# A macaron transformer block on eight cores: four LN1 tiles turned by TensorE, DRAM tensors in blocks of 512 columns, K, Q and V weights in paced pieces

### What is the reference?

```python
def _layernorm(x, axis=-1, eps=1e-5):
    m = jnp.mean(x, axis=axis, keepdims=True)
    v = jnp.var(x, axis=axis, keepdims=True)
    return (x - m) / jnp.sqrt(v + eps)

def _coupling_net(h, ...):             # widths 1024 -> 1024 -> 512 -> 256 -> 1, exact GELU
    h = _gelu(h @ w1 + b1); h = _gelu(h @ w2 + b2); h = _gelu(h @ w3 + b3)
    return jax.nn.sigmoid(h @ w4 + b4)

def _L0_ffn_ref(x, ...):
    gf = _global_net(x.mean(axis=1, keepdims=True), ...)     # 1024 -> 512 -> 256 -> 1
    out = x
    for _ in range(3):
        tf = _coupling_net(out, ...)
        combined = 0.7 * gf + 0.3 * tf
        coupling = 0.1 + adaptive_range * (combined - 0.5) * 2.0
        out = out + coupling * _twist(out)   # quarters a,b,c,d -> c,-d,-a,b
    return out

def _L0_attn_ref(x, ...):                    # 16 heads of 64, LoRA of rank 8 on QKV and projection
    q, k, v = split(_lora_linear(x, W_qkv, b_qkv, A_qkv, B_qkv))
    out = softmax(q @ k.T * 64 ** -0.5) @ v
    return _lora_linear(out, W_proj, b_proj, A_proj, B_proj)

x = x + 0.5 * _L0_ffn_ref(_layernorm(x), ...)     # x: (8, 2048, 1024) f32
x = x + _L0_attn_ref(_layernorm(x), ...)
x = x + 0.5 * _L0_ffn_ref(_layernorm(x), ...)     # the same FFN weights
```

### Which lines change?

The first four LN1 tiles are no longer turned by a transposing DMA: TensorE multiplies the tile's eight 128x128 blocks with an identity into PSUM ("tp") and ScalarE copies the 1024 columns to `XT` ("xe"); GpSimd makes the identity. Later tiles and all GELU outputs go by transposing DMA as before. Large DRAM tensors (x, x1, x2, y, biases, most weights) are laid out as blocks of 128 rows and 512 columns, so that a contiguous piece is 2 KB where it was 4, 8 or 16 KB; the bytes are the same. The four pieces each of the K and Q weights are released one by one after certain layer-2 products ("f1l2") and not all at one point; the V weights also wait for the last net's `hT`. In the fill of the tail, four K and Q products move from turn 8 to turn 9, and the selector products of blocks 0 and 1 are issued among later products: those of block 0 among the V products of block 1, those of block 1 among the K products of block 2. On ScalarE, the normalisation of tiles 12 and 13 moves ahead of net (2, 0). Some semaphores are merged.

```diff
     for b in (0, 1):
         for i in range(8):
             yield "mv", b, i
-            if i == 1:
-                yield "selk", b
-            if i == 5:
-                yield "selq", b
+            if b and i in (1, 5):
+                yield ("selk" if i == 1 else "selq"), 0
     for b in (2, 3):
         yield "low", b
         for p in range(CH):
             yield "mk", b, p
+            if b == 2 and p in (2, 6):
+                yield ("selk" if p == 2 else "selq"), 1
         for p in range(CH):
...

 OUT = {x: i for i, x in enumerate(x for x in mid_order() if x[0] in ("mk", "mq", "mv"))}
 HEAD = list(mid_head())
...

 def tensor_order(f):
     if f == "f1":
-        yield from uv(0, 0, 1, 2, 3, 4, 5, 6, 7)
...

 def scalar_order(f):
     if f == "f1":
-        yield from [("ap", 0), ("ap", 1), ("g", 0, 0, 0), ("g", 0, 0, 1), ("v", 0, 0), ("ap", 2), ("ap", 3), ("v", 0, 1)]
+        yield from [("ap", 0), ("xe", 0), ("ap", 1), ("xe", 1), ("g", 0, 0, 0), ("g", 0, 0, 1), ("v", 0, 0), ("ap", 2),
+                    ("ap", 3), ("v", 0, 1), ("xe", 2), ("xe", 3)]
         yield from net(0, 0)
         yield from [("g", 1, 0, 0), ("ap", 4), ("ap", 5), ("g", 1, 0, 1), ("v", 1, 0), ("ap", 6), ("ap", 7), ("v", 1, 1)]
         yield from net(1, 0)
         yield from [("ap", 8), ("g", 2, 0, 0), ("ap", 9), ("g", 2, 0, 1), ("ap", 10), ("v", 2, 0), ("ap", 11),
                     ("v", 2, 1)]
-        yield from net(2, 0)
-        yield from [*(("ap", t) for t in range(12, 16)), ("gc",), ("g", 0, 1, 0), ("g", 0, 1, 1)]
+        yield from [("ap", 12), ("ap", 13), *net(2, 0), ("ap", 14), ("ap", 15), ("gc",), ("g", 0, 1, 0), ("g", 0, 1, 1)]
         yield from net(0, 1)
...

 def sync_order(f):
     if f == "f1":
-        yield from [("xt", 0), ("xt", 1), ("h", 0, 0, 0), ("h", 0, 0, 1), ("xt", 2), ("xt", 3), ("h", 1, 0, 0),
...
-    xs = din("xs", [NT, 128, D])
+    xs = din("xs", [NT, 2, 128, 512])
...
+    Wqk = din("Wqk", [8, 4, 128, 512])
+    Wva = din("Wva", [2, 8, 128, 512])
...
-    cw1 = din("cw1", [2, 128, 4 * D])
...
+    cw1 = din("cw1", [2, 8, 128, 512])
...
+    def rows(dram):
+
+        return dram.rearrange("b p f -> p b f")
+
+    def cut(sb):
+        return sb.rearrange("p (b f) -> p b f", f=512)
...
+    NTP = 4
+
+    def wait_xt(eng, t, stage):
+
+        if stage == "f1" and t < NTP:
+            eng.wait_ge(sem("xe"), t + 1)
+        else:
+            eng.wait_ge(sem("xT%d" % t), 16 * (LNO[stage] - (t < NTP)))
...
+    TPB = (2048, 3072)
...
-            if what == "gs":
+            if what == "tp":
+                t, = of
+                pe.wait_ge(sem("f1ap"), t + 1)
+                if t == 0:
+                    pe.wait_ge(sem("ident"), 1)
+                if t >= 2:
+                    pe.wait_ge(sem("xe"), t - 1)
+                for c in range(CH):
+                    o = TPB[t % 2] + c * TL
+                    mm = pe.matmul(PS[0:128, o:o + TL], xnp[t % NXP][:, c * 128:(c + 1) * 128], ident[:],
+                                   start=True, stop=True)
+                mm.then_inc(sem("tp"), 1)
+            elif what == "gs":
...
-                    pe.wait_ge(sem("xT%d" % (2 * s + i)), 16 * LNO[f])
+                    wait_xt(pe, 2 * s + i, f)
...
                         pe.wait_ge(sem("w2"), 16)
+                        pe.wait_ge(sem("xe"), NTP)
...
+            elif what == "xe":
+                t, = of
+                act.wait_ge(sem("tp"), t + 1)
+                act.activation(xt_tile(t), PS[0:128, TPB[t % 2]:TPB[t % 2] + D].rearrange("p (c t) -> p c t", c=CH), AF.Copy
+                               ).then_inc(sem("xe"), 1)
...
     def load_xp(pool, t):
         if t >= 8:
             pool.wait_ge(sem("f1ap"), t - 7)
-        pool.dma_start(xlp[t % 8][:], xs[t]).then_inc(sem("xp%d" % (t % 8)), 16)
+        pool.dma_start(cut(xlp[t % 8][:]), rows(xs[t])).then_inc(sem("xp%d" % (t % 8)), 16)
+
+    def load_qk(pool, dst, q0, q, when):
+
+        pool.wait_ge(sem("f1l2"), 2 * (NET["f1"][when] + 1))
+        pool.dma_start(cut(dst[:, q * 2048:(q + 1) * 2048]), rows(Wqk[q0 + q])).then_inc(sem("wqk_%d" % q), 16)
...
             for h in range(2):
-                pool.dma_start(wcn1["f1"][h][:], cw1[h]).then_inc(sem("f1w1_%d" % h), 16)
-            pool.dma_start(B1["f1"][:], b1r).then_inc(sem("f1B1"), 16)
+                pool.dma_start(cut(wcn1["f1"][h][:]), rows(cw1[h])).then_inc(sem("f1w1_%d" % h), 16)
+            pool.wait_ge(sem("consts"), 1)
+            pool.affine_select(ident[:], ident[:], pattern=[[-1, 128]], compare_op=ALU.is_equal, fill=0.0, base=0,
+                               channel_multiplier=1).then_inc(sem("ident"), 1)
+            pool.dma_start(cut(B1["f1"][:]), rows(b1r)).then_inc(sem("f1B1"), 16)
             load_xp(pool, 2)
             load_xp(pool, 3)
-            pool.dma_start(wcn2[:], cw2).then_inc(sem("w2"), 16)
+            pool.dma_start(cut(wcn2[:]), rows(cw2)).then_inc(sem("w2"), 16)
...
             for s in range(NSL):
-                for when, dst, q0, name in ((4, Wk, 4, "wk"), (5, Wq, 0, "wq")):
-                    if s == when - 1:
-                        pool.wait_ge(sem("f1z"), 2 * (ZED["f1"][when, 2] + 1))
-                        for q in range(4):
-                            pool.dma_start(dst[:, q * 2048:(q + 1) * 2048], Wqk[q0 + q]).then_inc(sem("%s_%d" % (name, q)), 16)
+                if s == 3:
+                    pool.wait_ge(sem("f1z"), 2 * (ZED["f1"][4, 2] + 1))
+                    load_qk(pool, Wk, 4, 0, (5, 1))
+                    load_qk(pool, Wk, 4, 1, (6, 0))
+                if s == 4:
+                    load_qk(pool, Wk, 4, 2, (5, 1))
+                    load_qk(pool, Wk, 4, 3, (4, 2))
+                if s == 5:
+                    pool.wait_ge(sem("f1z"), 2 * (ZED["f1"][5, 2] + 1))
+                    load_qk(pool, Wq, 0, 0, (7, 0))
+                    load_qk(pool, Wq, 0, 1, (6, 1))
+                    load_qk(pool, Wq, 0, 2, (5, 2))
+                    load_qk(pool, Wq, 0, 3, (5, 2))
                 if s == 6:
                     pool.wait_ge(sem("f1z"), 2 * (ZED["f1"][7, 2] + 1))
+                    k = NET["f1"][7, 2]
+                    for i in range(2):
+                        pool.wait_ge(sem("f1hT%d%d" % (k % 4, i)), 16 * (k // 4 + 1))
                     for q in range(2):
-                        pool.dma_start(Wv[:, q * 4096:(q + 1) * 4096], Wva[q]).then_inc(sem("wv_%d" % q), 16)
+                        pool.dma_start(cut(Wv[:, q * 4096:(q + 1) * 4096]), rows(Wva[q])).then_inc(sem("wv_%d" % q), 16)
...
+            dve.memset(ident[:], 1.0)
...
+    def blocks(a):
+
+        return a.reshape(a.shape[:-1] + (-1, 512)).swapaxes(-3, -2)
```

More of the change, by code:

```diff
@@ L92 @@
 HEAD = list(mid_head())
-TAIL = {8: (2,) * 9, 9: (1, 1, 2, 2, 2, 2), 10: (2, 2, 2)}
+TAIL = {8: (1, 1, 1, 1, 2, 2, 2, 2, 2), 9: (1, 1, 2, 2, 3, 5), 10: (2, 2, 2)}
 def tail_fill(t):
@@ L118, in tensor_order @@
     if f == "f1":
-        yield from uv(0, 0, 1, 2, 3, 4, 5, 6, 7)
+        yield from [("tp", 0), ("tp", 1), *uv(0, 0, 1, 2, 3, 4, 5, 6, 7), ("tp", 2), ("tp", 3)]
         yield from net(0, 0, (uv(1, 0), uv(1, 1), uv(1, 2)))
@@ L245, in sync_order @@
     if f == "f1":
-        yield from [("xt", 0), ("xt", 1), ("h", 0, 0, 0), ("h", 0, 0, 1), ("xt", 2), ("xt", 3), ("h", 1, 0, 0),
+        yield from [("h", 0, 0, 0), ("h", 0, 0, 1), ("h", 1, 0, 0),
                     ("xt", 4), ("xt", 5), ("h", 1, 0, 1), ("xt", 6), ("xt", 7), ("xt", 8), ("h", 2, 0, 0), ("xt", 9),
@@ L280, in din @@
         return nc.dram_tensor(name, list(shape), F32, kind="ExternalInput").ap()
-    xs = din("xs", [NT, 128, D])
+    xs = din("xs", [NT, 2, 128, 512])
     pack = din("pack", [128, 19])
[L284 to L287, removed]
+    b1r = din("b1r", [2, 128, 512])
+    bpr = din("bpr", [2, 128, 512])
+    Wqk = din("Wqk", [8, 4, 128, 512])
+    Wva = din("Wva", [2, 8, 128, 512])
     Aqp = din("Aqp", [128, CH * 8])
@@ L292, in build_program @@
     Bpj = din("Bpj", [8, D])
-    cw1 = din("cw1", [2, 128, 4 * D])
[L294 to L300, removed]
+    cw1 = din("cw1", [2, 8, 128, 512])
+    cw2 = din("cw2", [8, 128, 512])
+    cw3 = din("cw3", [2, 128, 512])
+    gw1 = din("gw1", [8, 128, 512])
+    gw2 = din("gw2", [2, 128, 512])
+    y = nc.dram_tensor("y", [NT, 2, 128, 512], F32, kind="ExternalOutput").ap()
+    x1d = nc.dram_tensor("x1d", [NT, 2, 128, 512], F32, kind="Internal").ap()
+    x2d = nc.dram_tensor("x2d", [NT, 2, 128, 512], F32, kind="Internal").ap()
+    def rows(dram):
+        return dram.rearrange("b p f -> p b f")
+    def cut(sb):
+        return sb.rearrange("p (b f) -> p b f", f=512)
     def at(name, shape, dtype, off):
@@ L397, in build_program @@
     NXP = len(xnp)
+    ident = kb("ident", [128, 128], BF16, 106)
     Wk = kb("Wk", [128, CH * D], BF16, 74)
@@ L449, in build_program @@
     LNO = {"f1": 1, "n2": 2, "f2": 3}
+    NTP = 4
[4 more added lines that the diff above has]
```

(91 more changed lines are left out.)

### Where does the old version spend its time?

The page is one execution under the profiler, slowest core; times in us unless marked ns, Lnnn a source line. Parts: engine busy times, 40 slices in busy tenths (PEclk is TensorE's granted clock), DMA queues, the critical chain, the costliest instruction groups (busy, mean ns, idle before and its releaser), DMA issues.

```text
span 1503.3 us, 23076 instructions; the slowest of 8 cores (1476.3 to 1503.3 us)
## 1 busy us (share of the span) xinstructions
PE 1233.5 (82%) x7782; PEld 565.0 (38%) x7782; DVE 783.0 (52%) x1498; ACT 884.3 (59%) x1139; POOL 55.2 (4%) x107
## 2 busy tenths in 40 slices
PE   0766668969967999998889999999999876999961
PEld 0334445644433333322222332233323334566641
DVE  2236358863464110145566566666666742576764
ACT  0234235544533223399999999999999222555541
POOL 1000000011010000000000000000000000000010
PEclk9987889989988999999999999999999997999996
DMA  9697436687255000120001112113111553346552
GB/s 199 119 118 106 76 64 124 130 169 140 60 125 125 0 1 1 35 107 1 1 29 36 36 39 61 57 50 64 36 36 36 105 104 79 64 116 158 120 140 85
DMA packets 172690, 118.48 MB, mean 79 GB/s; under 512 B 154640, under 2 KB 154640, under 8 KB 170912
## 3 DMA queue, kind: packets, MB, share of 16 engines
q1 hardware_dynamic: 157968, 60.85, 21.5%
q0 software_dynamic: 14608, 56.15, 15.0%
HBM read 68.79 MB, written 25.17 MB: 62 GB/s over the span
## 4 chain that ended last, share of the span: by engine, by line
PE 50%; ACT 21%; DMA 10%; issue 8%; DVE 5%; DVEq 2%; SPq 2%; ACTq 0%; POOL 0%; POOLq 0%
ACT PT L1178 18%; PE PS L526 10%; PE PS L507 10%; PE PS L935 7%; PE PS L1126 4%; PE PS L949 4%; DMA f1hT<-f1hb 4%; PE PS L1085 4%; PE PS L1145 3%; PE PS L539 3%; DMA f2hT<-f2hb 2%; DMA XT<-xnp 2%; PE PS L1153 2%; SPq L875 2%; DMA XT<-xn 1%
## 5 line engine op out<-in xcount | busy, mean ns | idle before, releaser
L1178 ACT ACTIVATE PT<-PS,biasP 128x1024 bf16<-128x1024 f32 x512 | 520.6, 1159 | 16.6 <-PE PS L1126 16.5
L1126 PE MATMUL PS<-Q,K 64*128 64x512 bf16 x1024 | 201.4, 383 | 44.1 <-ACT PT L1178 40.2
L1145 PE MATMUL PS<-PT,vals 128*64 128x512 bf16 x1024 | 209.2, 405 | 0.4 <-ACT PT L1178 0.4
L507 PE MATMUL PS<-f1wcn,XT 128*128 128x512 bf16 x384 | 100.9, 407 | 62.9 <-DMA XT<-xn 48.5
L526 PE MATMUL PS<-f1hT,wcn 128*128 128x256 bf16 x768 | 102.5, 299 | 53.8 <-DMA f1hT<-f1hb 53.7
L1126 PEld LDWEIGHTS PS<-Q,K 64*128 64x128 bf16 x1024 | 57.6, 92 | 177.4 <-issue 177.2
L526 PE MATMUL PS<-f2hT,wcn 128*128 128x256 bf16 x768 | 97.6, 291 | 29.4 <-DMA f2hT<-f2hb 29.1
L526 PEld LDWEIGHTS PS<-f1hT,wcn 128*128 128x128 bf16 x768 | 81.1, 107 | 74.5 <-issue 56.2
L1189 DVE RECIPROCAL rec<-rec 64x512 f32<-64x512 f32 x32 | 107.0, 3345 | 2.9
L1153 PE MATMUL PS<-PT,ones_c 128*32 128x512 bf16 x1024 | 102.6, 391 | 0.0
L1145 PEld LDWEIGHTS PS<-PT,vals 128*64 128x64 bf16 x1024 | 56.1, 106 | 117.3 <-issue 117.3
(11 more groups left out here) (187 smaller groups left out, 1426.0 us busy)
## 6 DMA issues: line engine op xcount, KB each, us to landing
f1xl<-xs POOLq DMA_DIRECT2D x22, 512.0 KB, 6.5
x1d<-f1xl POOLq DMA_DIRECT2D x16, 512.0 KB, 6.6
xr<-x1d SPq DMA_DIRECT2D x16, 512.0 KB, 3.3
x2d<-xr SPq DMA_DIRECT2D x16, 512.0 KB, 3.5
f2xl<-x2d POOLq DMA_DIRECT2D x16, 512.0 KB, 4.4
y<-f2xl POOLq DMA_DIRECT2D x16, 512.0 KB, 3.0
wpf<-Wpj SPq DMA_DIRECT2D x4, 1024.0 KB, 8.0
f1wcn<-cw POOLq DMA_DIRECT2D x2, 1024.0 KB, 17.0
```

Source lines behind the costliest of these rows:

```text
L507: mm = pe.matmul(PS[0:128, o:o + 512], xt_chunk(2 * s + i, kc), rhs, start=(kc == 0), stop=(kc == CH - 1))
L1126: mm = pe.matmul(PS[0:128, s0 + 512 * h:s0 + 512 * h + QBL], KB[kt // 4][64 * h:64 * h + 64, ko:ko + 128], QB[qb][64 * h:64 * h + 64, p * ...
L1145: pe.matmul(PS[64 * h:64 * h + 64, o:o + QBL], vals[:, v:v + 64], PT[(g - 2) % 4][:, h * QBL:(h + 1) * QBL], start=(kt == 0), stop=(kt == ...
L1178: act.activation(PT[g % 4][:], PS[0:128, s0:s0 + 1024], AF.Exp, bias=biasP[:, p:p + 1], scale=0.125).then_inc(sem("t_exp"), 1)
```

### How long did it take before?

| what | value |
|---|---|
| time, median of 3 runs | 1505.0 us (1500.59 to 1567.07) |
| the profiled execution: its own time; span of its slowest core | 1504.87 us; 1503.3 us |
| spans of the 8 cores | 1476.3 to 1503.3 us |
| granted TensorE clock of the 8 cores, as a share of full speed | 0.925 to 0.950 |
| busy share of the span: TensorE, VectorE, ScalarE | 82%, 52%, 59% |
| DMA packets; those under 512 B | 172690; 154640 |
| bytes moved by GpSimd's queue (q0); its packets | 56.15 MB; 14608 |
| chain that ended last: TensorE, ScalarE, DMA, issue | 50%, 21%, 10%, 8% |
| a 128x1024 activation of ScalarE from PSUM (L1178), mean | 1159 ns |
| a weight load of TensorE, 128x128 (L507), mean | 103 ns |

### What did the forecast say?

In the first 480 us TensorE was taken to lack operands, waiting for transposing DMAs in queues crowded by loads. Gains of 25 + 12 + 8 = 45 us gave 1460 us, range 1435 to 1488.

### Faster or slower?

The kernel now needs 2.4% less time.

The changed kernel takes 1467.5 us (median of 4 runs) where the kernel before takes 1510.3 us beside it. In some runs of either kernel one die has a lower granted clock and takes longer; the ratio and all times from here on are of the other runs (before: 1500.6 and 1505.0 us, after: 1465.7 to 1467.8 us). Their ratio is 0.976, 95% interval 0.972 to 0.980, so about 36 us are gained.

The account below looks back on a forecast made before the run.

Parts of the forecast that it names:

- K burst: GELU transpose at 312.56 us, 19.66 us long while K weights arrive at once: paced, 4 to 8 us, 12 us gained.
- Four transposes off the queues: First LN1 tiles: products and an eviction, 2.5 us per tile, replace four transposing DMAs; chain 43 us shorter, 25 us counted.
- Selector products and fill: Block 0's K selector product no longer waits 8.1 us for VectorE's squares, and moved head products fill gaps: 8 us.
- Blocks of 512 columns: Packet length halved or quartered: transposes slip between a little more easily, loads cost about the same, net 0.
- way to the other side: Shorter packets slow loads by a quarter over 200 us, 50 us more; kernel about 1540 us; slower given 0.04.
- Attention and the second FFN stay: Attention and the second FFN were to stay as they are, with no gain counted.

### Why was the prediction right, and where its sum was not?

The forecast was 1460 us with a range of 1435 to 1488 us; 1467.5 us was measured. The mechanism was right: in the first 480 us TensorE waits for transposing DMAs that stand among weight and x loads, and the change shortens these waits. As means of the eight cores, TensorE's waits in the first 560 us for transposing DMAs and for normalised tiles fall from 113.5 to 85.3 us. That is 28 us, and attention starts 28 us earlier (599.1 against 626.8 us).

Where the gain arises: 14 us by the end of the fourth net; 3 us up to the 17th; 12 us more at the 18th net, where the burst of K weights fell before and the step from the 17th was 21.0 us and is 9.3 us; nothing in attention itself; 7 us behind it. By parts of the change, in spans as means of the eight cores: normalising tiles 12 and 13 ahead of the third net, put alone into the kernel before, takes it from 1489.0 to 1482.9 us; with pacing, the new fill and the moved selector products as well it is 1471.6 us; with the turned tiles and the blocks of 512 columns, the whole change, 1455.7 us. That is 6, 11 and 16 us of 33, in this order of adding, and of the last 16 only 6 are there when attention starts; 9 arise behind it. The main cause is thus that TensorE's operands no longer stand as long behind the loads, in the first four nets (14 us) and in the K burst (12 us).

The sum of 45 us came near the 36 us in part by luck: two terms were too large, and 5 to 6 us from the order of the two normalisations and 7 us behind attention, at which the forecast put nothing, made up for some of it.

- *Four transposes off the queues, 43 us shorter chain, 25 us kept.* The price of a turned tile was right (1.02 us of products and 1.02 us of copy against an estimate of 2.5 us), the term was too large. The first W1 product does start 23 us earlier (21.6 against 44.5 us), but the first GELU outputs then go into the same crowd: their transposing DMA takes 23 us on the chain. At the end of the fourth net 14 us are left, and about 5 of them come from the order of the two normalisations (158.7 against 163.9 us with that order alone), a line of the change that the prediction passed over. Nor is the rest the turned tiles' alone. With the four tiles turned by DMA again the kernel took 1464.3 and 1468.6 us, with the old layout alone 1460.6 and 1463.2 us, both no worse than the whole change; with both put back 1479.1 and 1483.9 us. At the start of attention each alone is even better than the two together: 592.0 us with the tiles by DMA, 592.5 us with the old layout, 599.1 us with the whole change, 604.9 us with neither. Behind attention this evens out (861.8, 860.4, 857.1 and 866.1 us).
- *K burst, 12 us.* This held in size: the lead grew from 17.3 to 28.9 us between the 17th and 18th net, and the transpose on the slowest core's chain fell from 19.66 to 8.48 us. The forecast gave it all to the pacing; the shorter pieces do as much. From the 17th to the 19th net it is 24.3 us with both, 29.3 us with the shorter pieces alone, 29.6 us with the pacing alone and 37.2 us with neither, all with the turned tiles (with the tiles by DMA as well, pacing alone gives 24.3 us).
- *Selector products and fill, 8 us.* The wait for squares went (the product of block 0 now stands one block later, not two), and nothing was left of it at the start of attention: the lead was 28.9 us at the 18th net and 27.7 us there. Pacing makes the Q weights late (a 9.3 us DMA on the chain, 3.1 us of wait), and V products wait 5.6 us for an eviction. What the new places and fill do is to bear the pacing: with the old ones and the paced weights TensorE waited 16.0 us for Q and the kernel took 1478 to 1482 us. With unpaced weights they are worth 3 us of mean span (1459.3 against 1461.9 us).
- *Blocks of 512 columns, net 0.* Undone alone they cost nothing, which agrees in size but hides two effects. Small DMAs on SyncE's queue land sooner: the constants take 6.2 to 7.1 us on the eight cores, and 12.8 to 14.9 us with the old layout alone put back. And the loads are slower, 188 GB/s against 213 GB/s in the first 40 us of core 3. The pieces are down to a half, a quarter or an eighth, not only to a half or a quarter. The forecast's way to the other side, loads slower by a quarter, thus came about by half and did no harm at the end.
- *Attention and the second FFN stay.* Attention did (535.0 to 536.3 us from its first to its last exponential in all ten kernels). Behind its start the mean span fell by another 7 us; 4 to 5 us of that lie behind the last W1 product of the second FFN, a stretch of 74.8 to 75.7 us in all five kernels with the short blocks and 77.8 to 79.6 us in all five with the old layout. For the rest no run gives a cause.

The Trainium skill, "DMA: Bandwidth & Descriptors", section "Queues, rings and completion order", says that each DMA engine goes round the queues packet by packet. By that, and if a shorter piece is a shorter packet, the transposes would get through sooner. The trace agrees for the constants and for the K burst. It does not for the first GELU transposes: with the turned tiles the longest took 21.8 to 24.8 us with short pieces and 8.1 to 10.5 us with long ones, and 8.1 to 13.2 us with short pieces where the four tiles go by DMA and the GELU transposes are issued 10 us later. This points to the moment of issue as what counts there, but no run changed it alone.

### What carries over to other kernels?

When the same operand waits behind a crowd at several links of a chain, freeing one link pays only up to the next one that meets the crowd: ask when the next transfer is issued and what loads its engine will have set free by then, before counting the whole wait as gained. Test the parts of a bundled change by undoing pairs as well as single parts: here turned tiles, layout and pacing cost at most 4 us when undone alone, and the pair of turned tiles and layout 16 us. Look at the marks on the way and not at the end alone: attention started 7 us earlier with either of that pair undone. A load that is paced to protect one consumer comes late for another, so its consumer's order has to move with it.

### What was not expected of the hardware?

With the DMA engines busy, pieces of 2 KB in DRAM moved 7.52 MB in the first 40 us and pieces of 4 to 16 KB 8.52 MB; in the first 28 us, when no transposing DMA has been issued yet in either, 4.6 to 5.0 MB and 5.2 to 5.4 MB on the eight cores. The Trainium skill, "DMA: Bandwidth & Descriptors", section "Specifications", puts the size from which a transfer reaches line rate at 512 B. Here a step above that still cost 9 to 12%, and the measurement decides; most packets of the short pieces were of 512 B to 2 KB (3308 of 5370), since weights are halved by the cast to bf16.

In all six kernels with the turned tiles the stretch of the second FFN from its first W1 product to its global sum took 52.3 to 53.2 us, in all four without them 54.2 to 54.7 us, though that part of the program is the same; this stays open.
